# Keys as rows with a ones column beside the values, splitting, softmax and lists in one program, and fillers and down weights sent during the last blocks

## The chip, the core and the metric

The kernel runs on one core of a Trainium2 chip. The metric is the time on the device in microseconds. TensorE (PE) multiplies matrices, VectorE (DVE), ScalarE (ACT) and GpSimd (POOL) work on tiles of 128 partitions in on-chip memory, and the sync engine (SP) and GpSimd issue transfers. The engines run their own queues in order and meet at semaphores.

## The reference

A graph layer on 6250 nodes of 256 features and 200,000 edges, sorted by target. With xn the normalised x:

```python
deg = segment_sum(ones, dst) + 1;  dinv = rsqrt(deg)        # with self loops
h = xn @ W_gnn
gnn = prelu(segment_sum(h[src] * dinv[src] * dinv[dst], dst) + self loop + b_gnn)
q, k, v = split(xn @ W_qkv)                 # 4 heads of 32
k = softmax(k, over the nodes)
mix = (q * 32**-0.5) @ (k.T @ v, per head) @ W_out + b_out
x = x + gnn + mix
x = x + moe(layernorm(x))                   # 8 experts of 512, the best 2 by gate, softmax of the two
```

## The kernel before

Nodes are 49 blocks of 128 (the last has 106). The kernel is a row of programs, each with one queue per engine; the next begins when all engines have ended the one before.

- **First program.** x comes in, rows are normalised (L326), turned by TensorE (L377) and multiplied with the weights (`products`, L363 to L369): the features h, the values as rows and the keys as columns (L369 has the weight as stationary operand and the block as moving one). ScalarE copies h to `x_all` and values and keys to `kv_all` (L343, L344). The turned block is sent to HBM (`spill`, L386) for later. 35 blocks (`SPLIT`) are projected here; among them TensorE counts degrees with one-hot products (L525), and at the end it makes the degree table (L541).
- **Second program.** h times dinv is split in three bfloat16 parts, block by block: the first part by ScalarE (L886, `first_part`), the rest by VectorE (L812, into `rest_buf` of seven blocks), the second part by VectorE (L802), the third by GpSimd (L844). GpSimd gathers the edge list of each block with an indirect transfer (L755), 21 of the 49 here. Meanwhile ScalarE and TensorE project the last 14 blocks, two in each seventh of seven blocks. VectorE takes the greatest key of all (L807 to L829).
- **Third program** (a conditional one between them runs nothing for these inputs). Exponentials of the keys as columns less the one greatest key (L1071), four blocks at a time; TensorE turns them (L1146), VectorE copies them (L1083), TensorE multiplies with the values (L1154) and with a column of ones (L1156). GpSimd gathers the other 28 lists. VectorE splits the lists into low digit and key for both halves of the partitions (L1090 to L1101, `split_lists`), TensorE folds the halves with a matrix `fold` (L1165, `stack`), VectorE keeps them (L1107). At the end come the context and the mixing weight (L1122 to L1190).
- **Fourth program, block steps 0 to 49.** In step s TensorE multiplies the adjacency of block s with the three parts of all 49 blocks (L1477, 147 products), builds the next block's adjacency between them from one-hot tiles (L1434, hot tiles by VectorE L1327, copied by ScalarE L1291), and finishes block s-1: `mixed` (L1445) needs x and the turned block from HBM (`load_block`, L1051 and L1052, two buffers); VectorE makes residual, normal, gate choice and the row's slot in its expert's region (L1338 to L1399); GpSimd scatters the normalised row twice to `x_rows` (L1279). The sync queue stores the block (L1253), waits for this store to land, and loads block s+1 into the same buffer.
- **Experts, same program.** After step 49 the sync queue sends the eight down weights (L1262), into the memory of the parts; then, when the counts are known (VectorE's plan, L1637 to L1655), one filler of 128 rows to the end of each expert's region (L1560); and when fillers, scatters and stores have landed, it loads the 105 tiles of 128 rows (L1571). TensorE turns a tile (L1707), multiplies up (L1718) and down (L1727); GpSimd adds the result to the output with an indirect transfer (L1587).

## Time and profile before

| what | value |
|---|---|
| median of 3 runs | 1748.61 us (1748.13 to 1749.4) |
| profiled execution | 1745.28 us, its span 1743.7 us |
| busy in the span | TensorE 1624.3 us (93%), VectorE 1088.7, ScalarE 680.8, GpSimd 402.0 |
| mean granted TensorE clock | 0.957 of full speed |
| first program | to about 131.5 us |
| second and third program | to 278.2 us |
| block steps | 278.2 to about 1315 us |
| experts | first tile on TensorE at 1334.03 us, end at 1743.7 us |

Times in rows are us from the span's start. A row of the timeline has start, duration, engine, line and operation, and in square brackets how long the engine was idle before it and whose work released it. The granted clock is 1.0 at 2.4 GHz and 0.5 at 1.2 GHz.

### The profile page before, as it was taken

To read this page: it belongs to the slowest core of one execution; us is meant where nothing else is said; L and a number is where in the kernel's file an instruction comes from. 1 tells how busy PE (TensorE), PEld (TensorE's weight loads), DVE (VectorE), ACT (ScalarE), POOL (GpSimd) and SP (SyncE) were. 2 spreads that over 40 slices of the span, in tenths; PEclk is the share of its full clock that TensorE was granted. 3 is DMA by queue.
4 is the path that set the end of the run, shared out by engine and by line. 5 is a ranking of instruction groups with operands and counts; after the bars stand their busy time and mean duration, and the time that the engine had idled before them with its cause. 6 is when DMAs were issued, how large, how long until landed. Compare 5 with 4: busy or idle time off the path is not lost.

```text
span 1743.7 us, 46982 instructions
## 1 busy us (share of the span) xinstructions
PE 1624.3 (93%) x15196; PEld 1465.6 (84%) x15197; DVE 1088.7 (62%) x3021; ACT 680.8 (39%) x1687; POOL 402.0 (23%) x374
## 2 busy tenths in 40 slices
PE   5985497999999999999999999999994999999996
PEld 4875496888888888888888888888883999999996
DVE  6677677666666666666666666666643555445453
ACT  3535512433343333343333443434322444444442
POOL 3217560011111111111111111111111444444443
PEclk9997757999999999999999999999996999999998
DMA  7101014001000100000010111000005444444441
GB/s 245 52 27 38 28 30 145 26 31 33 33 33 30 36 30 30 30 30 30 30 33 33 33 32 34 30 30 30 31 28 162 71 70 69 72 68 67 72 71 27
DMA packets 81479, 88.62 MB, mean 51 GB/s; under 512 B 11413, under 2 KB 75026, under 8 KB 81286
## 3 DMA queue, kind: packets, MB, share of 16 engines
q1 hardware_dynamic: 58022, 56.25, 11.0%
q0 software_dynamic: 23408, 31.77, 9.5%
q8 instruction: 25, 0.41, 0.1%
q14 instruction: 24, 0.20, 0.0%
HBM read 47.32 MB, written 42.40 MB: 51 GB/s over the span
## 4 chain that ended last, share of the span: by engine, by line
PE 79%; DMA 2%; DVE 1%; issue 1%; SPq 1%; POOL 0%; POOLq 0%; ACT 0%; DVEq 0%
PE psum_all L1477 46%; PE psum_all L1718 10%; PE psum_all L1727 10%; PE psum_all L1434 8%; PE psum_all L1445 2%; DMA out<-kv_region 2%; PE psum_all L1707 1%; PE psum_all L1460 1%; PE psum_all L1453 1%; PE psum_all L1446 1%; DVE kv_region L1327 1%; SPq L1559 0%; SPq L1560 0%; POOL out L1587 0%; DMA x_rows<-kv_region 0%
## 5 line engine op out<-in xcount | busy, mean ns | idle before, releaser
L1477 PE MATMUL psum_all<-r_region,kv_region 128*128 128x256 bf16 x7203 | 913.9, 272 | 0.0
L1477 PEld LDWEIGHTS psum_all<-r_region,kv_region 128*128 128x128 bf16 x7203 | 662.6, 98 | 71.5 <-issue 0.2
L1291 ACT CAST kv_region<-psum_all 128x490 bf16<-128x490 f32 (+1 forms) x637 | 357.9, 563 | 620.7 <-PE psum_all L1434 620.5
L1279 POOL DMA_INDIRECT x_rows<-wk,slot_i x98 | 123.2, 1257 | 917.9 <-DVE slot_i L1399 893.9
L1327 DVE TENSOR_TENSOR kv_region<-iota_lo,lists 128x1024 bf16<-128x1024 bf16 x392 | 270.1, 689 | 17.0 <-PE psum_all L1434 7.7
L1434 PE MATMUL psum_all<-kv_region 128*128 128x98 bf16 x3136 | 250.6, 209 | 4.4 <-DVE kv_region L1327 4.1
L1434 PEld LDWEIGHTS psum_all<-kv_region 128*128 128x128 bf16 x3136 | 211.8, 98 | 20.8 <-DVE kv_region L1327 6.6
L1587 POOL DMA_INDIRECT out<-kv_region x105 | 164.7, 1569 | 251.4 <-DMA out<-kv_region 147.9
L1327 DVE TENSOR_TENSOR kv_region<-iota_key,lists 128x784 bf16<-128x784 bf16 x392 | 219.2, 559 | 0.0
L1718 PE MATMUL psum_all<-kv_region 128*128 128x128 f32 x1680 | 206.4, 276 | 0.0
L1727 PE MATMUL psum_all<-r_region,kv_region 128*128 x840 | 198.5, 379 | 0.0
L1718 PEld LDWEIGHTS psum_all<-kv_region 128*128 128x128 f32 x1680 | 197.6, 193 | 0.1
L1610 ACT ACTIVATE kv_region<-psum_all,kv_region 128x128 f32<-128x128 f32 x420 | 120.2, 369 | 138.3 <-PE psum_all L1718 138.3
L1727 PEld LDWEIGHTS psum_all<-r_region,kv_region 128*128 128x128 f32 x840 | 151.7, 190 | 16.3
L1664 DVE COPY kv_region<-g_region 128x1024 f32 x105 | 72.9, 694 | 91.7 <-issue 53.2
L1370 DVE TENSOR_TENSOR gate<-psum_all,gate_bc 128x8 f32<-128x8 f32 x49 | 8.2, 167 | 177.0 <-PE psum_all L1460 177.0
L1679 DVE TENSOR_TENSOR kv_region<-psum_all,g_region 128x256 f32<-128x256 f32 x105 | 44.6, 425 | 99.6 <-PE psum_all L1727 89.8
L1602 ACT COPY kv_region<-psum_all 128x256 f32<-128x256 f32 x105 | 39.1, 373 | 105.9 <-PE psum_all L1707 105.9
L1391 DVE TENSOR_TENSOR picked<-picked,picks 128x8 bf16<-128x8 bf16 x49 | 8.0, 163 | 97.8 <-PE psum_all L1467 97.8
L363 PE MATMUL psum_all<-io 128*128 128x256 f32 x196 | 59.0, 429 | 2.1 <-ACT io L338 2.1
L377 PE MATMUL psum_all<-ident,io 128*128 128x128 f32 x98 | 22.4, 316 | 35.8 <-ACT io L326 35.7
L1707 PE MATMUL psum_all<-ident,kv_region 128*128 128x128 f32 x210 | 40.7, 276 | 14.9 <-DMA kv_region<-x_rows 14.9
(249 smaller groups left out, 1492.4 us busy)
## 6 DMA issues: line engine op xcount, KB each, us to landing
kv_region<-x_rows SPq DMA_DIRECT2D x105, 129.0 KB, 2.2
io<-xnt SPq DMA_DIRECT2D x49, 128.0 KB, 2.1
r_region<-in_x SPq DMA_DIRECT2D x12, 512.0 KB, 4.6
io<-in_x SPq DMA_DIRECT2D x48, 128.0 KB, 2.0
out<-io SPq DMA_DIRECT2D x48, 128.0 KB, 1.7
xnt<-io POOLq DMA_DIRECT2D x34, 128.0 KB, 2.0
g_region<-in_L_ffn_W SPq DMA_DIRECT2D x8, 512.0 KB, 9.2
r_region<-in_L_ffn_W SPq DMA_DIRECT2D x8, 512.0 KB, 7.3
```

Source lines behind the costliest of these rows:

```text
L363: pe.matmul(ps_hv[r][:, 0:D], x_t[:, k, :], wgnn_sb[:, k, :], start=(k == 0), stop=(k == KC - 1))
L1279: pool.indirect_dma_start(out=x_rows[:, :], in_=x_row[0:n, rb, c, :], in_offset=None, out_offset=bass.IndirectOffsetOnAxis(ap=slot_i[0:n, ...
L1291: act.copy(adj[:, r, :, k * BANK_COLS:k * BANK_COLS + n], ring[:, 0:BLOCKS * BANK_COLS].rearrange("p (i q) -> p i q", q=BANK_COLS)[:, :, 0 ...
L1327: last = dve.tensor_tensor(hot[:, slot, :, :, :], iota[:].unsqueeze(1).to_broadcast([P, UNIT // JN, n, JN]), mine.unsqueeze(2).to_broadcas ...
L1434: last = pe.matmul(ring[:, 0:BLOCKS * BANK_COLS].rearrange("p (i q) -> p i q", q=BANK_COLS)[:, :, 2 * n:2 * n + 2], hot_lo_u[:, slot, at / ...
L1477: last = pe.matmul(ps_am[r][:, 0:D], adj[:, r, i, :], parts[:, i, j, :], start=(i == 0 and j == 0), stop=(i == BLOCKS - 1 and j == PARTS - 1),
L1587: pool.indirect_dma_start(out=out, in_=y_out[:, q % YRING, :], in_offset=None, out_offset=bass.IndirectOffsetOnAxis(ap=x_in[:, q, D:D + 1] ...
L1610: last = act.activation(hid_t[:, r, f, :], ps_up[r][:, f * P:(f + 1) * P], ACT.Relu, bias=b1_st[:, r, f:f + 1])
L1664: dve.tensor_copy(w1_st[:, r, :, :].rearrange("p k f -> p (k f)"), w1_sb[:, bass.ds(e, 1), :, :].rearrange("p a k f -> p (a k f)"))
L1707: last = pe.transpose(ps_ft[r][:, n * P:(n + 1) * P], x_in[:, q, n * P:(n + 1) * P], ident[:])
L1718: last = pe.matmul(ps_up[r][:, f * P:(f + 1) * P], w1_st[:, r, n, f * P:(f + 1) * P], x_in_t[:, r, n, :], start=(n == 0), stop=(n == KC - 1))
L1727: last = pe.matmul(ps_dn[r][:, 0:D], hid_t[:, r, f, :], row(w2_sb[:, bass.ds(e, 1), f, :]), start=(f == 0), stop=(f == FC - 1))
```

## The change

It does these things:

- Keys are made as rows like the values, so values and keys are one product of 256 columns. A block in `kv_all` is 257 words: keys, values and a one.
- The softmax takes the greatest key per column over the rows (`column_tops`, `top_of_all`, `top_row`), which is then reduced to the one greatest key; VectorE subtracts it in place (`less`), ScalarE takes the exponential in place (`exponent`), and TensorE multiplies the keys with values and the one in one product of 129 columns (`context`). No turning and no copy of the exponentials is left.
- Splitting, softmax and lists are one program. The first program projects 43 blocks (8 more, around the degree products), the merged one 6 (four in the first seventh, two in the second). The second part is ScalarE's, the third part is VectorE's for odd blocks and GpSimd's for even ones, between its 49 gathers. The list split works on one half, and the fold is gone: `stack` writes the two halves of a bank with 28 products per seventh (64 by 64).
- Loads of blocks 0 and 1 are issued at the end of the merged program.
- Fillers are sent in step 46 (`FILL_AT` = 45), from where each expert's rows stand ahead of block 45: 640 rows for each of 8 experts, enough to cover all rows that may follow. GpSimd's scatter of block 45 waits for all of them. The down weights are sent during step 48, each when the last product on its memory is through.

```diff
+AFTER_COUNT = 9
 SPLIT = BEFORE_COUNT + 2 * SECTIONS + AFTER_COUNT
...
+FILL_AT = BLOCKS - 4
...
-                for k in range(KC):
-                    last = pe.matmul(ps_hv[r][:, D + P:D + 2 * P], wqkv_sb[:, k, HID:2 * HID],
-                                     x_t[:, k, :], start=(k == 0), stop=(k == KC - 1))
+                    last = pe.matmul(ps_hv[r][:, D:2 * D], x_t[:, k, :], wqkv_sb[:, k, HID:3 * HID],
+                                     start=(k == 0), stop=(k == KC - 1))
                 last.then_inc(s_hv, 1)
...
+        def column_tops(dve, c):
+            to = (c + 1) * SEVENTH if c < 6 else BLOCKS - 1
+            dve.wait_ge(s_kept, to)
+            dve.tensor_reduce(top7[:, c, :], kv_all[:, c * SEVENTH:to, key_at].rearrange("p b n -> p n b"),
+                              AX_X, ALU.max).then_inc(s_top, 1)
...
-                over_blocks(pe, body, SPLIT - AFTER_COUNT, SPLIT)
+                over_blocks(pe, body, SPLIT - AFTER_COUNT, SPLIT - AFTER_COUNT + 4)
...
+                over_blocks(pe, body, SPLIT - AFTER_COUNT + 4, SPLIT - AFTER_COUNT + 6)
                 pe.wait_ge(s_deg, 3)
                 pe.matmul(psum[7][:, 0:1], ones[:], flag[:, 3:4], start=True, stop=True).then_inc(s_deg, 1)
+                over_blocks(pe, body, SPLIT - AFTER_COUNT + 6, SPLIT)
...
+                for c in range(2):
+                    column_tops(dve, c)
...
+                for c in range(2, EARLY_TOPS):
+                    column_tops(dve, c)
...
+        Z_OPS = 5
+        PROJECT = [4, 2, 0, 0, 0, 0, 0]
...
+        quads_of = {2: range(0, 7), 3: range(7, QUADS + 1)}
...
+                def rest(b):
+                    n = b % SEVENTH
+                    dve.wait_ge(s_hi, b + 1)
+                    if b % 2 == 1:
+                        wait(dve, s_low_even, (b - SEVENTH) // 2 + 1)
+                    dve.scalar_tensor_tensor(out=rest_buf[:, n, :], in0=x_all[:, b, :], scalar=dinv[:, b:b + 1],
+                                             in1=parts[:, b, 0, :], op0=ALU.mult, op1=ALU.subtract
+                                             ).then_inc(s_rest, 1)
+
+                def low_odd(b):
+                    dve.wait_ge(s_mid, b + 1)
+                    dve.tensor_tensor(parts[:, b, 2, :], rest_buf[:, b % SEVENTH, :], parts[:, b, 1, :], ALU.subtract)
...
+                def less(n):
+                    m, those = quad_rows(n)
+                    dve.wait_ge(s_toprow, 2)
+                    keys = kv_all[0:m, those, key_at]
+                    dve.tensor_tensor(keys, keys, ps_top[0:m, P:2 * P].unsqueeze(1).to_broadcast(
+                        [m, keys.shape[1], P]), ALU.subtract).then_inc(s_less, 1)
...
+                def split_lists(c):
+                    mine = slice(c * SEVENTH, (c + 1) * SEVENTH)
...
+                    dve.tensor_scalar(lo_i, ell[:, mine, :], P - 1, None, ALU.bitwise_and).then_inc(s_z, 1)
+                    dve.tensor_scalar(hi_i, ell[:, mine, :], 6, -2, ALU.arith_shift_right,
+                                      ALU.bitwise_and).then_inc(s_z, 1)
+                    dve.tensor_tensor(inside, iota_k[:].unsqueeze(1).to_broadcast([P, SEVENTH, SLOTS]),
+                                      deg_m[:, mine].unsqueeze(2).to_broadcast([P, SEVENTH, SLOTS]),
+                                      ALU.is_lt).then_inc(s_z, 1)
+                    dve.wait_ge(s_z, Z_OPS * c + 3)
+                    dve.tensor_tensor(z_lists[:, 0, :, :], lo_i, inside, ALU.mult).then_inc(s_z, 1)
+                    dve.scalar_tensor_tensor(out=z_lists[:, 1, :, :], in0=hi_i, scalar=half_k[:, 0:1], in1=inside,
+                                             op0=ALU.add, op1=ALU.mult).then_inc(s_z, 1)
...
+                for c in range(7):
+                    for n in range(SEVENTH):
+                        b = c * SEVENTH + n
+                        rest(b)
+                        if b % 2 == 0 and b > 0:
+                            low_odd(b - 1)
+                        if c == 2 and n == 1:
+                            top_row()
+                    if c == 1:
+                        for d in range(EARLY_TOPS, 7):
+                            column_tops(dve, d)
+                        top_of_all()
+                    for q in quads_of.get(c, ()):
+                        less(q)
+                    if c == 5:
+                        dve.wait_ge(s_c, 1)
+                        dve.tensor_copy(wq_t.rearrange("p k n -> p (k n)"), ps_b[:, 0:D]).then_inc(s_cev, 1)
+                        dve.wait_ge(s_c, 2)
+                        dve.tensor_copy(ctx_mt, ps_a[:, 0:P]).then_inc(s_cev, 1)
+                    if c == 6:
+                        dve.wait_ge(s_c, 3)
+                        dve.tensor_copy(ctx_w, ps_a[:, P:P + D]).then_inc(s_cev, 1)
+                    if c >= 3:
+                        keep_lists(c - 3)
...
+                def low_even(b):
...
-                                       row(parts[:, bass.ds(b, 1), 1, :]), ALU.subtract).then_inc(s_low, 1)
-
...
+                                       ALU.subtract).then_inc(s_low_even, 1)
...
-                    low_part(b, b % SEVENTH)
+                for b in range(BLOCKS):
                     gather_lists(pool, b)
-                for b in range(EARLY_LISTS, BLOCKS):
-                    low_part(b, b % SEVENTH)
+                    if b % 2 == 0:
+                        low_even(b)
...
+                def first_part(b):
                     act.wait_ge(s_kept, b + 1)
-                    wait(act, s_rest, b if isinstance(c, int) and c == 6 else b - 1)
...
+                    wait(act, s_rest, b if b >= 6 * SEVENTH else b - 1)
...
+                def second_part(b):
+                    act.wait_ge(s_rest, b + 1)
+                    act.copy(parts[:, b, 1, :], rest_buf[:, b % SEVENTH, :]).then_inc(s_mid, 1)
+
+                def exponent(q):
+                    m, those = quad_rows(q)
+                    act.wait_ge(s_less, q + 1)
+                    keys = kv_all[0:m, those, key_at]
+                    act.activation(keys, keys, ACT.Exp).then_inc(s_exp, 1)
+
+                for c in range(7):
+                    for n in range(SEVENTH):
+                        if n < PROJECT[c]:
+                            b = FIRST_OF[c] + n
+                            body(b, b % 2, (b - 1) % 4)
+                            if b == BLOCKS - 1:
+                                turned(b, 0, b % 4)
+                                keep(b - 1, 1)
+                                keep(b, 0)
+                        b = c * SEVENTH + n
+                        first_part(b)
+                        if b > 0:
+                            second_part(b - 1)
+                    for q in quads_of.get(c - 1, ()):
+                        exponent(q)
+                second_part(BLOCKS - 1)
...
+                def stack(c):
+                    pe.wait_ge(s_z, Z_OPS * (c + 1))
+                    wait(pe, s_listed, c)
+                    for j in range(2):
+                        for n in range(SEVENTH):
+                            for h in range(2):
+                                at = slice(h * NODE_PAIRS, (h + 1) * NODE_PAIRS)
+                                last = pe.matmul(ps_stack[j][at, n * NODE_PAIRS:(n + 1) * NODE_PAIRS],
+                                                 z_lists[at, j, n, :], ident_b[at, at], start=True, stop=True)
+                    last.then_inc(s_stack, 1)
+
+                def context(n):
+                    m, those = quad_rows(n)
+                    pe.wait_ge(s_exp, n + 1)
+                    for b in range(BLOCKS)[those]:
+                        last = pe.matmul(ps_c[:, 0:P + 1], kv_all[0:m, b, key_at], kv_all[0:m, b, value_at],
+                                         start=(b == 0), stop=(b == BLOCKS - 1), skip_group_check=True)
+                    last.then_inc(s_ctx, 1)
+
...
+                pe.transpose(ps_top[:, 0:P], top, ident[:]).then_inc(s_toprow, 1)
+                pe.wait_ge(s_top, 11)
+                pe.transpose(ps_top[:, P:2 * P], top_bc, ident[:]).then_inc(s_toprow, 1)
+                stack(0)
+                for q in quads_of[2]:
+                    context(q)
+                stack(1)
+                for q in quads_of[3]:
+                    context(q)
+                stack(2)
+                pe.wait_ge(s_cm, 1)
+                pe.transpose(ps_a[:, 0:P], ctx_m, ident[:]).then_inc(s_c, 1)
...
+                if isinstance(b, int) and b == FILL_AT:
+                    sp.wait_ge(s_fillat, 1)
+                    for e in range(EXPERTS):
+                        to = sp.value_load(fill_i[0:1, e:e + 1], min_val=0, max_val=EXPERTS * REGION - FILL_ROWS)
+                        sp.dma_start(x_rows[bass.ds(to, FILL_ROWS), :].rearrange("(a p) n -> p a n", p=P),
+                                     filler.unsqueeze(1).to_broadcast([P, FILL_ROWS // P, ROW])
+                                     ).then_inc(s_filled, 16)
...
+                    for e in range(EXPERTS):
+                        sp.wait_ge(s_used, e + 1)
+                        sp.dma_start(w2_sb[:, e, :, :], w2[e].rearrange("(f p) d -> p f d", p=P)).then_inc(s_w2, 16)
 
...
                 pool.wait_ge(s_slot, b * SLOT_OPS + SLOT_OPS)
                 pool.wait_ge(s_copy, b + 1)
+                if isinstance(b, int) and b == FILL_AT:
+                    pool.wait_ge(s_filled, EXPERTS * 16)
...
+                if isinstance(b, int) and b == FILL_AT:
+                    dve.tensor_copy(fill_i[:], place[0:1, 2, :]).then_inc(s_fillat, 1)
...
+                        if isinstance(s, int) and s == BLOCKS - 1 and i in LAST_USE:
+                            last.then_inc(s_used, 1)
...
-            for n in range(EXPERTS):
-                to = sp.value_load(per_i[0:1, 2, n:n + 1], min_val=0, max_val=EXPERTS * REGION - P)
-                sp.dma_start(x_rows[bass.ds(to, P), :], filled).then_inc(s_filled, 16)
             for r in range(2):
...
             sp.wait_ge(s_plan, PLAN)
```

## Rows read from the trace of the kernel before

**Rows 1.** The page's chain that ended last, shares of the span by engine.

```profile
PE 79%; DMA 2%; DVE 1%; issue 1%; SPq 1%; POOL 0%; POOLq 0%; ACT 0%; DVEq 0%
```

**Rows 2.** The windows view: stretch, length, engines' busy us, granted clock, DMA.

```profile
133.28:278.20 144.92, 97.53 (x568) 87.93 (x568) 104.54 (x206) 53.60 (x125) 84.40 (x99) 0.72 0.11 29
```

**Rows 3.** Timeline, VectorE, both boundaries: start, duration, engine, line, work.

```profile
133.28 0.19 DVE L783 TENSOR_SCALAR dinv<-deg 128x49 f32<-128x49 f32 x1 [1.82 <-issue]
...
278.20 0.69 DVE L1327 TENSOR_TENSOR kv_region<-iota_lo,lists 128x1024 bf16<-128x1024 bf16 x1 [0.65 <-PEq L1055]
```

**Rows 4.** The gap before the experts: timeline, chain, and L1279 in the block loop.

```profile
1303.29 2.78 PE L1477 MATMUL psum_all<-r_region,kv_region 128*128 128x256 bf16 x24
...
1318.14 1.55 POOL L1279 DMA_INDIRECT x_rows<-wk,slot_i  x1 [0.30 <-issue]
...
1318.85 9.95 SPq L1560 DMA_DIRECT2D x_rows<-kv_region  x8
...
1328.46 2.55 DMA x_rows<-kv_region
...
1334.03 0.69 PE L1707 MATMUL psum_all<-ident,kv_region 128*128 128x128 f32 x2 [14.53 <-DMA kv_region<-x_rows]
...
L1279 POOL DMA_INDIRECT x_rows<-wk,slot_i x86: 968/1164/1382, 412.7 to 1288.4; - x86
...
DMA to landing us min/median/max: 2.6/2.9/4.1
```

**Rows 5.** Timeline, TensorE: one projection block, and the degree products.

```profile
58.44 0.38 PE L377 MATMUL psum_all<-ident,io 128*128 128x128 f32 x2
...
58.66 1.03 PE L363 MATMUL psum_all<-io 128*128 128x256 f32 x4
...
59.52 0.61 PE L366 MATMUL psum_all<-wk,io 128*128 128x128 f32 x4
...
60.41 0.38 PE L377 MATMUL psum_all<-ident,io 128*128 128x128 f32 x2
...
125.45 3.65 PE L541 MATMUL psum_all<-g_region 64*128 64x49 f32 x16 [4.53 <-DVE flag L711]
```

**Rows 6.** Timeline, ScalarE and VectorE in the last seventh of the splitting.

```profile
207.14 0.51 ACT L886 ACTIVATE r_region<-r_region,dinv 128x256 bf16<-128x256 f32 x1
...
208.01 0.48 DVE L812 SCALAR_TENSOR_TENSOR g_region<-r_region,dinv 128x256 f32 x1 [1.86 <-ACT r_region L886]
...
208.89 0.51 ACT L886 ACTIVATE r_region<-r_region,dinv 128x256 bf16<-128x256 f32 x1
```

**Rows 7.** Lines by form, 131 to 215 us: busy us, mean ns, idle before.

```profile
L844 POOL TENSOR_TENSOR r_region<-g_region,r_region 128x256 bf16<-128x256 f32 x49 | 34.9, 719 | 20.5 <-DVE r_region L802 20.1
...
L802 DVE CAST r_region<-g_region 128x256 f32 x42 | 24.8, 601 | 0.0
...
L812 DVE SCALAR_TENSOR_TENSOR g_region<-r_region,dinv 128x256 f32 x42 | 22.3, 538 | 16.0 <-POOL r_region L844 9.3 <-ACT r_region L886 6.3
...
L755 POOL DMA_INDIRECT g_region<-src_pad,ptr_i x21 | 20.6, 979 | 3.3 <-issue 3.3
```

**Rows 8.** Lines by form, 215 to 278 us, and a stack in the timeline.

```profile
L1071 ACT ACTIVATE g_region<-kv_region,kmax 128x512 f32<-128x512 f32 x12 | 8.6, 721 | 30.7 <-PE psum_all L1146 30.5
...
L1101 DVE SCALAR_TENSOR_TENSOR g_region<-g_region 128x448 bf16<-128x448 int32 x14 | 8.1, 616 | 0.0
...
270.92 0.93 PE L1165 MATMUL psum_all<-fold,g_region 128*128 128x64 bf16 x14 [2.76 <-DVE g_region L1101]
```

**Rows 9.** Timeline around step 46, the up weights' issue, and the spare fillers' window.

```profile
1265.26 0.17 DVE L1399 TENSOR_REDUCE slot_i<-place 128x2 int32<-128x16 f32 x1
...
1288.04 1.03 PE L1445 MATMUL psum_all<-mix_w,io 128*128 128x256 f32 x4
...
284.00 5.50 SPq L1244 DMA_DIRECT2D g_region<-in_L_ffn_W  x8
...
278.50:284.00 5.50, 3.43 (x34) 2.58 (x35) 5.50 (x11) 2.89 (x6) 0.10 (x2) 0.50 0.45 149
```

416 lines of the change are left out of this document (136 added, 280 removed).

## The prediction

> **What bounds the kernel now.** I read the page's chain first. It is TensorE for 79% of the span [rows 1], and nearly all of that is the adjacency product and the expert tiles, which the change leaves as they are. So the question is where TensorE is not the chain. The windows view gives two such stretches. Between 133.3 and 278.2 us TensorE is busy 97.5 of 144.9 us at a mean granted clock of 0.72 and VectorE 104.5 us [rows 2]: two short programs in which ScalarE, VectorE, GpSimd and TensorE hand small pieces to each other. The first (splitting the scaled features in three bfloat16 parts, with the last 14 projections) starts at 133.28; block building starts at 278.20, 144.9 us later [rows 3]. The second stretch is the gap from TensorE's last adjacency product (1303.29 + 2.78 = 1306.07) to its first expert tile (1334.03) [rows 4]. There a reader sees the order on the sync queue: eight down weight loads, then eight fillers (1318.85, 9.95 us of issuing), and only then the first tile load, which has to wait for the last filler to land (1328.46 + 2.55).
>
> **Projection products.** Values and keys are now one product of 256 columns with the block as stationary operand. Today's four instructions of 256 columns take 59.52 - 58.66 = 0.86 us, the two groups of four with 128 columns 60.41 - 59.52 = 0.89 us [rows 5]. Swapping 0.89 for 0.86 over 49 blocks is 1.5 us at most, and less where TensorE waits. I count 0. A block takes 60.41 - 58.44 = 1.97 us.
>
> **Eight more blocks in the first program.** Today TensorE falls idle 4.53 us ahead of 125.45, at 120.9, when it has done its last body [rows 5]. Three more bodies of 1.97 us end at 126.8. The sixteen degree products take 3.65 us at the cold clock, after an idle wait [rows 5]; on a busy TensorE I take half, 1.8 us. With the 0.3 us product behind them that is 128.9; two more blocks to 132.8, a small product 0.5, two more to 137.3. VectorE's four column maxima of 896 elements (an estimate of 1.1 us each, by a pass over 448 at 0.62 [rows 8]) lie inside these blocks. ScalarE's last copy adds 0.5: the program ends near 137.8. Today VectorE starts the second one at 133.28 after 1.82 us idle, so the first ended at 131.46 [rows 3]. **Term 1: +6.4 us.** The second program starts at 139.7. Bounds: +4 (everything hidden) to +9 (degree products cold, waits between).
>
> **The merged program**, in us from its start T. The pace is set by the exchange first part (ScalarE), rest (VectorE), second part (now ScalarE). In today's last seventh first to rest is 208.01 - 207.14 = 0.87 us and rest to the next first 0.88 us [rows 6]. The new order is first(b), second(b-1), and first(b) needs only rest(b-2). So two blocks cost 0.87 + 0.88 + 0.33 (a copy's pitch on ScalarE, an estimate from the 0.51 of a first part) = 2.08 us, 1.04 per block. VectorE needs 0.48 [rows 6] plus half a subtraction, whose nearest rows are GpSimd's 0.72 for the same work and VectorE's own 0.54 for the rest [rows 7]: 0.7 to 0.85, hidden. In the last seventh first(b) still needs rest(b-1): 1.75 us per block.
> - Start, as today: projections begin at +2.1. Seventh 0: four blocks of projection on ScalarE (four passes, 1.7 us) plus 0.88 each, three at 1.05, and 2 us because TensorE is cold here (mean clock 0.72 [rows 2]): 15.4. To 17.5.
> - Seventh 1: two projections and the drain of the last one (about 5 us through both engines), 7 blocks: 15. To 32.5. Three column maxima and their join, 4.6 us on VectorE: 37.
> - Seventh 2: seven blocks, about 0.9 us ahead: 6.5, the top row 0.5, seven subtractions of 512 elements at 0.62 pitch 4.5, one list split. The split loses two of seven passes; a pass over 448 elements with two inputs is 0.62 us, about 0.5 in pitch [rows 8]. Three of them, two simpler ones at 0.33 and the wait between are 2.3 us. To 51.
> - Seventh 3: 6.5 + six subtractions 3.5 + lists copied out (two casts as L1101's size, 1.1) + split 2.3: 64.5. The exponentials (13 x 0.72 [rows 8] and a table load) run on ScalarE while VectorE does this.
> - Seventh 4: 6.5 + 3.4 + wait for the last context product and its scaling 2: 76.5. Seventh 5: 6.5 + 0.7 + 3.4: 87. Seventh 6: 7 x 1.75 less the head start, 11.5, + 0.4 + 3.4: 102.5.
> - Tail: two more splits and three copies out, each pair with TensorE between. A stack is now 28 products of half the rows; fourteen take 0.93 us today [rows 8], so 1.7 us; with mix_w the tail is 15.5. **End at T + 118.**
>
> GpSimd is not later: 49 gathers at 0.98 + 0.3 and 25 subtractions at 0.72 [rows 7] are 81 us, and the last gather is asked for only at about 100. With 0.6 to the first build the new distance is 118.6, against 144.9. **Term 2: -26.3 us.** Bounds: VectorE's busy time alone, 49 x 0.48 + 24 x 0.5 + 7.6 + 4.6 + 16 + 7.7 + 7 = 78, plus 17 for projections and tail that nothing hides: -50 and 95; and the exchange nowhere overlapped, below.
>
> **The gap before the experts.** Fillers and down weights leave the sync queue. What is left ends last at the scatter of block 48: its second issue starts at 1318.14 and takes 1.55 us, beside the weight transfers; in the block loop such an issue has a median of 1.16 us [rows 4]. With the first one 0.4 us shorter the second starts at 1317.7 and lands 2.9 later (median [rows 4]): 1320.6. VectorE's plan is ready a little before. Today TensorE starts 1334.03 - 1331.01 = 3.0 us after the last filler has landed [rows 4], the tile load between. So 1320.6 + 3.0 = 1323.6 against 1334.03. **Term 3: -10.4 us** (-8 if the scatter lands late, -11.5 if early). The down weights need the last adjacency step: the eighth is free at product 21 of 49, about 8 us in, and 4.2 MB at the 331 GB/s worked out below are 13 us from the first, inside its 18 us.
>
> **The fillers in step 46.** Each is now 640 rows, 8 x 660 KB = 5.3 MB. Slots of block 45 are known at 1265.26; step 48 starts at 1288.04 [rows 9], and needs block 48, whose load is queued on the sync engine behind the fillers, block 46's store and its landing. Transfer: 149 GB/s at a busy share of 0.45 [rows 9] is 331 GB/s, 16 us. Issue: today a filler of 128 rows costs 9.95 / 8 = 1.24 us with its register load [rows 4]; up weights of 256 rows 5.50 / 8 = 0.69 [rows 9]. Extended to 640 rows: 1.7 plus 0.9, 2.6 us, 21 us for eight. From 1266.5 (a register load after the slots) the last is issued at 1287, store and load take 4 to 5: 1291 to 1292. **Term 4: +3 us**; 0 if the issue doesn't grow with rows (then 1283 + 4.5 is just in time), +8 at 3.3 us each. GpSimd waits for them too, but its scatter is next needed 3.5 us into step 48.
>
> **Sum:** +6.4 - 26.3 - 10.4 + 3 = -27.3 us. The profiled execution would go from a span of 1743.7 (1745.3 with what lies around it) to 1716; the median of the runs, 1748.6, to 1721.
>
> **A page's rule.** VectorE's rest took 0.48 us in the last seventh and 0.54 on average, and its one-input cast of the same 256 elements 0.60, more than the rest with its two [rows 6, 7]. The Trainium skill, SBUF - State Buffer, "SBUF: two separate sides", says that these two engines share a port pair as an exclusive lock: an operation of VectorE with two SBUF inputs, or in a two-port mode, and a GpSimd operation that reads SBUF block each other in full. By that rule 25 subtractions of GpSimd now fall among VectorE's rests, odd subtractions and splits, nearly all with two inputs; the rows show such stretching, so it is a rival.
>
> **Rivals.**
> - Lock: each of the 25 subtractions holds VectorE for its 0.72 us [rows 7], 18 us, none hidden: 1739. For it: the 0.60 of the cast. Against: VectorE has 0.3 us of slack per block, and the casts that suffered most move to ScalarE. Chance 0.10.
> - The exchange isn't overlapped: 36 blocks at 1.75 instead of 1.05 cost 25 us: 1746, within 0.2%. For it: the last seventh today. Against: there the wait is for the rest just before. 0.07.
> - VectorE-bound: half of the waits I count vanish: 1709, all of them 1698. 0.12.
> - The other side, slower: the fillers hold up block 48. If 640 rows cost five times today's 1.24 us, eight take 50 us, block 48 lands at 1321 instead of 1288, 33 us late, and terms 1 to 3 (-30.3) are gone: about 1751 to 1755. It decides from about 6.6 us per filler. Against: most of the 1.24 is the register load. 0.06.
> - The change does less than it says in the gap: some other wait (the landing of the scatters, 4.1 instead of 2.9) holds it: 1723. Inside the forecast.
>
> **Numbers.** The forecast, 1712 to 1732, has 0.61. With 0.12 below it, 0.10 near 1739, 0.07 near 1746, 0.06 above and 0.04 for anything else, a range of 1704 to 1739 leaves out some 0.2. A measurement of this kernel tells from no change what is beyond 0.2%, 3.5 us: faster 0.89, same 0.05, slower 0.06.
>
> **What would show it.** The first program ends near 137.8 and building starts near 258; rests come in pairs 2.1 us apart and 1.75 apart in the last seventh; TensorE is idle about 17 us between the last adjacency product and the first tile; step 48 begins late by the fillers' overrun and no other step does. I am wrong if the merged program takes over 145 us, if VectorE's subtractions stretch beside GpSimd's, or if a step in the block loop waits over 8 us for its load.

## The result, and the profile after

The changed kernel takes **1723.78 us** in the median (1723.43 to 1724.57), the kernel before 1748.37 beside it; the ratio is 0.9855, 95% interval 0.9843 to 0.9867. The forecast was 1721.0 with a range of 1704 to 1739. The profiled executions have spans of 1743.7 and 1722.3, 21.4 us apart. The medians are 24.6 apart, since the profiled execution of before was 3 us quicker than its own median. The places below are worked out against the 21.4.

| stretch | before | after | change | forecast |
|---|---|---|---|---|
| start of the second program | 133.28 | 146.26 | +13.0 | +6.4 |
| from there to the first build | 144.92 | 109.16 | -35.8 | -26.3 |
| builds and steps up to step 48 on time | 1009.84 | 1009.31 | -0.5 | 0 |
| step 48: wait for its block, cold clock behind it | 0 | 7.0 | +7.0 | +3 |
| last adjacency product to first expert tile | 27.96 | 21.76 | -6.2 | -10.4 |
| experts to the end | 409.67 | 410.81 | +1.1 | 0 |

The end is near the forecast by luck in part: two misses of opposite sign, +6.6 and -9.5 us, lie beside two smaller ones of +4 each. In spans the forecast of -27.3 missed by 5.9 us; in medians it missed by only 2.8, because the span of before that it started from was a quick one.

**The first program**, timeline of the changed kernel (start, duration, engine, line, work), to be held against [rows 3, 5]:

```profile
40.97 2.07 PE L503 MATMUL psum_all<-lists,ones 1*128 1x512 f32 x2 [6.01 <-DMA lists<-in_L_ffn_bias]
...
71.66 1.05 PE L517 MATMUL psum_all<-lists 128*64 128x512 bf16 x4
...
135.96 0.28 PE L552 MATMUL psum_all<-flag,ones 128*128 128x1 f32 x2
...
141.12 1.03 PE L365 MATMUL psum_all<-wk,io 128*128 128x256 f32 x4
...
146.26 0.19 DVE L809 TENSOR_SCALAR dinv<-deg 128x49 f32<-128x49 f32 x1 [9.46 <-issue]
```

The same two places before, and the windows view from 40 to 45 us of both kernels, first before, then after (engines' busy time, granted clock, DMA share, GB/s):

```profile
39.45 1.12 PE L500 MATMUL psum_all<-lists,ones 1*128 1x512 f32 x2 [2.67 <-DMA lists<-in_L_ffn_bias]
...
68.41 1.05 PE L514 MATMUL psum_all<-lists 128*64 128x512 bf16 x4
...
40.00:45.00 5.00, 5.00 (x25) 4.43 (x24) 4.53 (x21) 0.95 (x4) 0.54 (x1) 0.69 0.14 53
```

```profile
40.00:45.00 5.00, 4.04 (x11) 2.77 (x12) 4.69 (x19) 0.37 (x1) 0.00 (x0) 0.50 0.03 12
```

The reader is to see three things. The count begins at 71.66 instead of 68.41, 3.3 us late: TensorE had been idle for 6.0 us ahead of the bias products instead of 2.7, and works at the lower level of its clock (0.50, 1.2 GHz) afterwards. TensorE's last product ends at 142.15, where the forecast had 137.3 (with the 3.3: 140.6); behind the small product at 135.96 there are three more blocks. And from there to the next program are 4.1 us, not 1.9.

**The merged program**, windows view and timeline, to be held against [rows 2, 3, 6]:

```profile
146.26:255.42 109.16, 43.66 (x381) 36.19 (x381) 80.87 (x160) 54.84 (x142) 68.39 (x75) 0.64 0.11 29
...
180.45:228.27 47.82, 17.31 (x185) 15.93 (x185) 45.83 (x92) 28.61 (x69) 37.76 (x41) 0.64 0.09 19
```

```profile
169.26 0.48 DVE L831 SCALAR_TENSOR_TENSOR g_region<-r_region,dinv 128x256 f32<-128x256 f32 x1 [5.51 <-ACT r_region L972]
...
173.75 4.75 DVE L385 TENSOR_REDUCE lists<-kv_region 128x128 f32<-128x896 f32 x3
...
229.38 0.48 DVE L831 SCALAR_TENSOR_TENSOR g_region<-r_region,dinv 128x256 f32<-128x256 f32 x1 [0.30 <-ACT r_region L972]
...
230.50 0.48 DVE L831 SCALAR_TENSOR_TENSOR g_region<-r_region,dinv 128x256 f32<-128x256 f32 x1 [0.64 <-ACT r_region L972]
...
255.42 0.69 DVE L1319 TENSOR_TENSOR kv_region<-iota_lo,lists 128x1024 bf16<-128x1024 bf16 x1 [4.14 <-PEq L1085]
```

VectorE is busy 80.9 of 109.2 us. In the first two sevenths it stands still for most of the time, in one piece 5.5 us for the last projection. From the third to the sixth seventh (second row) it is busy 45.8 of 47.8 us: there it sets the pace itself. In the last seventh it waits again, and the rests are 1.12 us apart (229.38, 230.50), not 1.75.

**Step 46 to 48 and the gap**, timeline, to be held against [rows 4, 9]. The last two rows of the first group are L1243's landings and the windows view while the fillers move; the last row of the second is L1271's, for the two scatters of block 48:

```profile
1242.69 12.38 SPq L1243 DMA_DIRECT2D x_rows<-kv_region  x8
1255.11 1.30 SPq L1234 DMA_DIRECT2D out<-io  x1
1264.50 0.33 SPq L776 DMA_DIRECT2D io<-in_x  x1
...
1269.51 2.07 PE L1439 MATMUL psum_all<-mix_w,io 128*128 128x256 f32 x4 [4.62 <-DMA io<-xnt]
...
DMA to landing us min/median/max: 4.7/7.9/9.4
...
1243.91:1264.70 20.79, 20.79 (x226) 18.53 (x224) 11.07 (x35) 8.18 (x16) 0.00 (x0) 1.00 0.98 258
```

```profile
1286.95 2.78 PE L1471 MATMUL psum_all<-r_region,kv_region 128*128 128x256 bf16 x24
...
1301.55 1.54 POOL L1271 DMA_INDIRECT x_rows<-wk,slot_i  x1 [0.31 <-issue]
...
1309.32 8.49 SPq L1561 DMA_DIRECT2D kv_region<-x_rows  x8
...
1311.49 0.69 PE L1696 MATMUL psum_all<-ident,kv_region 128*128 128x128 f32 x2 [8.57 <-DMA kv_region<-x_rows]
...
DMA to landing us min/median/max: 5.0/5.9/6.8
```

The fillers are out after 12.38 us, 1.55 each, but they land over 21.4: the last is issued at 1254.7 and a landing takes up to 9.4. The DMA engines are busy (0.98) and move 258 GB/s. Then the store of block 46 is issued at 1255.11, and the load of block 48, which needs that store landed, only at 1264.50. Without the wait the step would start at 1264.73, 20.82 us (the length of a step) after the one before. It starts at 1269.51, 4.8 late, at half the clock (its first products take 2.07 us, step 47's 1.03), and its products take 20.2 us instead of 18.0: 7.0 us in all.

### The profile page after: what moved, and what is told of

The parts are those of the page before. It is cut to its first block, busy times and chain, and to the rows that moved or that the text cites. A ratio compares the mean times of both kernels' runs of the same rounds, so it can differ in the third digit from the quotient of the medians.

```text
span 1722.3 us, 46098 instructions
## 1 busy us (share of the span) xinstructions
PE 1587.5 (92%) x14953; PEld 1419.4 (82%) x14954; DVE 1072.4 (62%) x2979; ACT 692.9 (40%) x1736; POOL 389.3 (23%) x358
## 4 chain that ended last, share of the span: by engine, by line
PE 79%; DMA 3%; DVE 1%; SPq 1%; issue 1%; POOL 0%; POOLq 0%; ACT 0%; DVEq 0%
PE psum_all L1471 45%; PE psum_all L1707 10%; PE psum_all L1716 10%; PE psum_all L1428 8%; PE psum_all L1439 3%; DMA out<-kv_region 2%; PE psum_all L1696 1%; PE psum_all L1454 1%; PE psum_all L1447 1%; PE psum_all L1440 1%; DMA out<-io 1%; DVE kv_region L1319 1%; SPq L1242 0%; DMA x_rows<-wk,slot_i 0%; DMA io<-xnt 0%
## 5 line engine op out<-in xcount | busy, mean ns | idle before, releaser
L1271 POOL DMA_INDIRECT x_rows<-wk,slot_i x98 | 122.3, 1248 | 925.0 <-DVE slot_i L1393 860.9
L1439 PE MATMUL psum_all<-mix_w,io 128*128 128x256 f32 x196 | 52.5, 392 | 4.6 <-DMA io<-xnt 4.6
L362 PE MATMUL psum_all<-io 128*128 128x256 f32 x196 | 54.9, 405 | 0.6 <-ACT io L338 0.6
L781 POOL DMA_INDIRECT g_region<-src_pad,ptr_i x49 | 49.5, 1010 | 16.2 <-issue 10.6
```

The source lines that it names most:

```text
L362: pe.matmul(ps_hv[r][:, 0:D], x_t[:, k, :], wgnn_sb[:, k, :], start=(k == 0), stop=(k == KC - 1))
L1271: pool.indirect_dma_start(out=x_rows[:, :], in_=x_row[0:n, rb, c, :], in_offset=None, out_offset=bass.IndirectOffsetOnAxis(ap=slot_i[0:n, ...
L1439: pe.matmul(ps_am[r][:, D:2 * D], xt_ld[:, r, k, :], mix_w[:, k, :], start=(k == 0), stop=False)
```

## The experiments

Each kernel is the changed one with one thing different, unless said otherwise; times are medians, and the ratio is against the kernel before on the same chip. The runs were on several chips: of two kernels the difference by ratios and the one by medians lie up to 1.5 us apart.

**Fillers behind block 48's load** (and so of 512 rows, since fewer blocks remain).

```
-FILL_AT = BLOCKS - 4
+FILL_AT = BLOCKS - 3
```

> One thing changed in the changed kernel: the eight fillers start one step later, behind the load of block 48 (and are 512 rows instead of 640, since fewer blocks remain). Theory A (the trace of the changed kernel): block 48's load waited for the store of block 46 that stood behind 5.3 MB of fillers in the DMA queues, and cost TensorE 4.6 us idle and about 2.3 us of half clock behind it. With no load behind the fillers TensorE has no idle before step 48, and the gap before the experts stays at 21.8 us: 1723.8 - 7 = about 1717. Theory B (the fillers' bytes only move the wait): the scatters of blocks 46 and 47 and the down weights now stand behind the fillers, the buffer of block 48's rows comes free late, and the time stays within 2 us of 1723.8.

Measured: 1723.2 us (ratio 0.9859, 0.9839 to 0.9879). Theory B. Timeline:

```profile
1263.69 10.86 SPq L1243 DMA_DIRECT2D x_rows<-kv_region  x8
...
1284.48 0.96 POOL L1271 DMA_INDIRECT x_rows<-wk,slot_i  x1 [38.75 <-DMA x_rows<-kv_region]
...
1292.45 0.69 PE L1447 MATMUL psum_all<-ident,wk 128*128 128x128 f32 x2 [9.68 <-DVE wk L1356]
```

Step 48 starts on time (1264.75), but GpSimd gets to block 46's scatter only at 1284.48, when the fillers have landed, the buffer of block 48's rows comes free late, and TensorE waits 9.7 us for them where it waited 4.2. The stall has moved and kept its price within the noise.

**Fillers back behind the plan.**

```
-                if isinstance(b, int) and b == FILL_AT:      (sync queue, step 46)
...
+            sp.wait_ge(s_plan, 1)                            (sync queue, experts)
+            for n in range(EXPERTS):
...
+                sp.dma_start(x_rows[bass.ds(to, P), :], filled).then_inc(s_filled, 16)
```

> The changed kernel with the fillers back behind the plan (eight of 128 rows), down weights still during step 48. Theory A: step 48 starts with no wait (-7.0 against the changed kernel), and the gap before the experts grows from 21.8 to about 25 us (fillers issued in 9.95 us from the plan's first value on, 2.5 us landing, then the load): 1723.8 - 7 + 3 = about 1720. Theory B (the prediction's sizes: 3 us for the stall, 10.4 us for the gap): 1723.8 - 3 + 8 = about 1729.

Measured: 1718.25 us (0.9829, 0.9812 to 0.9846). Theory A. Timeline:

```profile
1293.55 9.83 SPq L1543 DMA_DIRECT2D x_rows<-kv_region  x8
...
1306.04 4.12 SPq L1554 DMA_DIRECT2D kv_region<-x_rows  x4
...
1308.07 0.69 PE L1690 MATMUL psum_all<-ident,kv_region 128*128 128x128 f32 x2 [11.34 <-DMA kv_region<-x_rows]
```

The gap (TensorE's last adjacency product ends at 1283.56) is 24.5 us, 2.7 more than with early fillers, and step 48 has no wait. **The early fillers cost some 5 us net:** 5.5 by the medians, 4.5 by the ratios, 7.0 - 2.7 = 4.3 by these two places of the profiles.

**Fillers and down weights both where they were.**

```
+            sp.wait_ge(s_ah, BLOCKS)                         (after the steps)
...
             for e in range(EXPERTS):
-                sp.wait_ge(s_used, e + 1)
                 sp.dma_start(w2_sb[:, e, :, :], ...).then_inc(s_w2, 16)
```

> The changed kernel with fillers and down weights both where they were before, so that only the merged program and the projection are new. Theory A: no wait before step 48 (-7.0), the gap back at 28.0 us (+6.2): 1723.8 - 0.8 = about 1723, so that the early fillers and weights together bring nothing. Theory B (the prediction's terms 3 and 4): they bring 7.4 us, and without them the kernel takes about 1731.

Measured: 1723.43 us (0.9860, 0.9840 to 0.9880). Theory A. The early down weights are worth 1723.4 - 1718.3 = 5.2 us, the early fillers take as much, and terms 3 and 4 together brought 0 instead of the 7.4 forecast. All of the gain is that of the merged program with the eight blocks moved ahead of it.

**Fillers from two queues**, on the kernel with fillers behind the plan.

```
-            for n in range(EXPERTS):                         (sync queue)
+            for n in range(EXPERTS // 2):                    (sync queue)
...
+            for n in range(EXPERTS // 2, EXPERTS):           (ScalarE's queue)
```

> The kernel with the fillers behind the plan (1718.25 us), but ScalarE's queue issues four of the eight. Theory A (the eight issues of 1.23 us each hold the first tile's load: issued from 1293.55 to 1303.38, landed by 1306.0, while the last scatter has landed at about 1302.6): fillers are out in 4.9 us, the scatter's landing ends the wait, and the first tile comes 3.2 us earlier: about 1715. Theory B (the scatters' landing or the landing of the fillers' bytes sets it anyway): within 1 us of 1718.25.

Measured: 1717.14 us (0.9822, 0.9807 to 0.9836), 1.1 less than with one queue. Nearer to theory B. Timeline, and the landings of the two last scatters:

```profile
1291.92 3.77 ACTq L1600 DMA_DIRECT2D x_rows<-kv_region  x4
...
1293.80 1.54 POOL L1261 DMA_INDIRECT x_rows<-wk,slot_i  x1 [0.31 <-issue]
...
1304.03 4.76 SPq L1554 DMA_DIRECT2D kv_region<-x_rows  x5
...
DMA to landing us min/median/max: 6.8/8.2/9.5
```

The fillers are out at 1295.7, 3.8 us after their first issue instead of 9.8. But the first load waits till 1304.03, and the last scatter, issued from 1293.80 on, lands after 9.5 us, at 1303.3: in this gap the scatter's landing ends last. It has grown too, from 8.3 us with one queue, and so took part of the gain.

**One block behind the count, fourteen projected in the merged program.**

```
-AFTER_COUNT = 9
+AFTER_COUNT = 1
-        PROJECT = [4, 2, 0, 0, 0, 0, 0]
+        PROJECT = [7, 7, 0, 0, 0, 0, 0]
```

> The changed kernel with one projection block behind the count instead of nine; the merged program projects all fourteen in its first two sevenths. Theory A (ScalarE bounds the first two sevenths: per projected block 0.61+0.37+0.37+0.38 us and 0.53+0.40 us for the split, 2.65 us for each of fourteen): the merged program starts about 13 us earlier (its start at 133.3 to 134) and its second seventh ends some 37 to 39 us in instead of 27.5: 1723.8 - 13 + 10 = about 1721. Theory B (TensorE and the handshakes bound them, 3.5 us a block as in the first blocks of the changed kernel's merged program, where TensorE runs at half clock): some 49 us in, 1723.8 - 13 + 21 = about 1732.

Measured: 1728.24 us (0.9884, 0.9864 to 0.9904), 4.5 slower. The windows are the first two sevenths, then two rows of the first program's end:

```profile
138.57:163.00 24.43, 23.72 (x99) 18.46 (x100) 7.28 (x21) 19.23 (x56) 11.54 (x13) 0.83 0.21 60
163.00:178.00 15.00, 12.66 (x60) 9.97 (x60) 3.94 (x8) 12.26 (x37) 6.79 (x9) 1.00 0.29 87
```

```profile
132.92 3.33 DVE L385 TENSOR_REDUCE lists<-kv_region 128x128 f32<-128x896 f32 x2
...
138.57 0.19 DVE L807 TENSOR_SCALAR dinv<-deg 128x49 f32<-128x49 f32 x1 [1.83 <-issue]
```

The two sevenths take 38.5 us (the next maxima begin at 177.07) instead of 27.5, theory A's number. Its cause isn't shown: in the first window TensorE is busy 23.7 of 24.4 us at a clock of 0.83, ScalarE 19.2. And the program starts only 7.7 us earlier instead of 13, since the column maxima, hidden under nine projections in the changed kernel, now stand ahead of its end. The move of eight blocks is worth 4.5 us.

**All low-part subtractions on VectorE** (so the rest waits for GpSimd no more).

```
-                        if b % 2 == 0 and b > 0:
+                        if b > 0:
                             low_odd(b - 1)
-                    if b % 2 == 0:                           (GpSimd)
-                        low_even(b)
```

> The changed kernel with all 49 low-part subtractions on VectorE, so that GpSimd has only the gathers in the merged program. In the changed kernel VectorE's operations are longer than undisturbed there (the rest 0.57 us in the mean against 0.48, a split's comparison 0.76 against 0.62). Theory A (the two engines' element-wise work holds each other up, a softer form of the prediction's lock rival): the stretch, about 8 us in all, goes; 25 subtractions of 0.42 come to VectorE, 18 of them in stretches where it has no idle time (+7.6): about 1724, with a mean rest of 0.48. Theory B (the stretch comes from the gathers' issue): it stays, and the time is about 1731. Theory C (no stretch worth speaking of on the path, VectorE is not the bound): within 1 us of 1723.8 with the rest's mean unchanged.

Measured: 1720.5 us (0.9838, 0.9825 to 0.9852), 3.3 faster. Lines by form in the merged program (busy us, mean ns, idle before), first of the changed kernel, then of this one:

```profile
L831 DVE SCALAR_TENSOR_TENSOR g_region<-r_region,dinv 128x256 f32<-128x256 f32 x49 | 27.6, 570 | 18.3 <-ACT r_region L972 18.1
L936 POOL TENSOR_TENSOR r_region<-g_region,r_region 128x256 bf16<-128x256 f32 x25 | 18.9, 755 | 10.8 <-ACT r_region L977 10.5
...
L867 DVE TENSOR_TENSOR g_region<-iota_k,deg_m 128x448 f32<-128x448 f32 x7 | 5.3, 764 | 0.0
```

```profile
L829 DVE SCALAR_TENSOR_TENSOR g_region<-r_region,dinv 128x256 f32<-128x256 f32 x49 | 23.5, 479 | 15.1 <-ACT r_region L969 15.1
L835 DVE TENSOR_TENSOR r_region<-g_region,r_region 128x256 bf16<-128x256 f32 x49 | 20.4, 416 | 0.0
...
L865 DVE TENSOR_TENSOR g_region<-iota_k,deg_m 128x448 f32<-128x448 f32 x7 | 4.3, 615 | 0.0
```

Theory A in its mechanism, and a better end than it gave. The stretch is gone, though all 49 gathers are still issued by GpSimd, so it was the subtractions. The rests lose 49 x 0.091 = 4.5 us, the comparisons 7 x 0.15 = 1.0, one of the list split's other passes 1.5; with this the 25 subtractions come nearly free: VectorE's busy time is 80.2 us instead of 80.9. VectorE's waits for ScalarE fall from 18.1 to 15.1, and these 3 us are most of what the program gains. From its start to the first build the program takes 105.7 us, not 109.2.

**The lists' copies on ScalarE.**

```
-                    if c >= 3:                               (VectorE)
-                        keep_lists(c - 3)
+                        if n == 3 and 3 <= c < 6:            (ScalarE)
+                            keep_lists(c - 3)
```

> The changed kernel with 13 of the 14 copies of the finished lists (0.615 us each in the mean, 8.0 us, behind waits of 2.6 us) on ScalarE instead of VectorE. Theory A (VectorE's row of work sets the merged program's end from the column maxima on): the program is 8 to 10 us shorter, about 1715. Theory B (the exchange of ScalarE and VectorE sets the pace in the last sevenths, and ScalarE's copies come in between): at most 3 us shorter, 1721 to 1724.

Measured: 1726.4 us (0.9872, 0.9856 to 0.9888), 2.6 slower; neither theory. Timeline:

```profile
210.33 0.97 ACT L973 CAST lists<-psum_all 128x448 bf16<-128x448 f32 x2 [2.15 <-PE psum_all L1034]
...
211.73 0.49 DVE L831 SCALAR_TENSOR_TENSOR g_region<-r_region,dinv 128x256 f32<-128x256 f32 x1 [3.26 <-ACT r_region L963]
```

ScalarE stands 2.15 us at the copy, because TensorE still has the context products ahead of that stack, and VectorE then stands 3.26 us for ScalarE's next first part. Work taken from the bounding engine went to the one that it waits for. From its start to the first build the program takes 109.9 us instead of 109.2, so this accounts for a part of the 2.6 us only; where the rest arises wasn't found.

**Column maxima folded element-wise.**

```
-                        for d in range(EARLY_TOPS, 7):
-                            column_tops(dve, d)
+                    dve.tensor_tensor(wide, kv_all[:, 28:35, key_at], kv_all[:, 35:42, key_at], ALU.max)
+                    dve.tensor_tensor(wide[:, 0:6, :], wide[:, 0:6, :], kv_all[:, 42:48, key_at], ALU.max)
```

> The changed kernel with the three late column maxima (4.75 us), the join (0.29) and the last reduction (1.66) done as element-wise maxima of whole block groups in place of reductions over a stride: 896, 768, 106x128 and 512 elements and the last reduction. Theory A (a strided reduction takes 1.9 ns an element, an element-wise maximum about 1.05): 0.98 + 0.85 + 0.29 + 0.57 + 1.66 = 4.35 in place of 6.7, so 1721.4. Theory B (it is the number of elements that counts, whatever the form): 1.73 + 1.49 + 0.29 + 1.0 + 1.66 = 6.2, so 1723.3.

Measured: 1723.89 us (0.9857, 0.9839 to 0.9874), no change. Timeline:

```profile
174.68 1.55 DVE L842 TENSOR_TENSOR g_region<-kv_region 128x896 f32<-128x896 f32 x1
...
178.19 1.67 DVE L853 TENSOR_REDUCE g_region<-g_region 128x128 f32<-128x896 f32 x1
```

The five operations take 5.1 us instead of 6.7 and the program is 0.8 us shorter, less than the runs can tell. A fold of 768 elements takes 0.96 us, a reduction over the stride 1.49; the first fold's 1.55 lies beside a subtraction of GpSimd.

**The first program's last store by SyncE.**

```
-                over_blocks(pool, lambda b, r: spill(pool, s_spill, b, r), 0, SPLIT - 1)
+                over_blocks(pool, lambda b, r: spill(pool, s_spill, b, r), 0, SPLIT - 2)
+                spill(sp, [None, s_spill_end], SPLIT - 2, 1)
```

> The changed kernel with the first program's last store of a turned block (block 41) issued by SyncE instead of GpSimd, whose last one is then that of block 40, some 2 us earlier. In the changed kernel TensorE ends the first program at 142.15 and the next starts at 146.26, while with one block behind the count VectorE ended it and the next followed in 1.83. Theory A (what keeps the boundary open is GpSimd, whose last store was issued at 140.42): the next program starts about 2 us earlier, 144.2, and the time is about 1722. Theory B (it is the time from TensorE's last product on, whatever GpSimd does): start at 146.3, time within 1 us of 1723.8.

Measured: 1719.77 us (0.9840, 0.9827 to 0.9854), 4.0 faster. Theory A. Timeline:

```profile
139.93 1.03 PE L366 MATMUL psum_all<-wk,io 128*128 128x256 f32 x4
...
142.41 0.19 DVE L811 TENSOR_SCALAR dinv<-deg 128x49 f32<-128x49 f32 x1 [6.81 <-issue]
```

From TensorE's end (140.96) to the next program are 1.45 us, not 4.1: 2.7 us were GpSimd's. With its last store near the end, its first instruction of the next program comes after 4.17 us of idle time in all ten kernels that have it so, and after 3.96 here; whether the 1.45 that are left are still GpSimd's isn't told apart. By the ratios the gain is 2.6 us. The other 1.2 us were already there at the count (70.47 instead of 71.66) and are of the kind that the next experiment is about.

**Keys and values as two products again, both as rows.**

```
-                    last = pe.matmul(ps_hv[r][:, D:2 * D], x_t[:, k, :], wqkv_sb[:, k, HID:3 * HID], ...)
...
+                        last = pe.matmul(ps_hv[r][:, D + at:D + at + P], x_t[:, k, :],
+                                         wqkv_sb[:, k, HID + at:HID + at + P], ...)
```

> The changed kernel with keys and values of a projected block as two products of 128 columns for each half of the input again (both as rows), in place of one of 256. Theory A (the prediction's nought for the merged products): the free pace goes from 1.95 back to 1.97 us a block, at most 1 us later in all: 1724 to 1725. Theory B (in the changed kernel's first program the merged products bring TensorE to its wait for the bias rows earlier, it idles 5.4 to 6 us there instead of 2.7, and its clock is at half in what follows): the idle time before the bias products is back at about 3 us, the count starts about 2 us earlier, and the time is about 1722 in spite of the slower products.

Measured: 1723.73 us (0.9864, 0.9849 to 0.9879): no change in the median, with runs from 1720.7 to 1725.9. Timeline of the profiled execution, whose span is 1719.0:

```profile
40.17 1.12 PE L504 MATMUL psum_all<-lists,ones 1*128 1x512 f32 x2 [1.81 <-DMA lists<-in_L_ffn_bias]
...
69.12 1.05 PE L518 MATMUL psum_all<-lists 128*64 128x512 bf16 x4
...
143.98 0.19 DVE L810 TENSOR_SCALAR dinv<-deg 128x49 f32<-128x49 f32 x1 [9.55 <-issue]
```

In this execution it went as theory B says: 1.8 us idle ahead of the bias products, these at full clock, the count 2.5 us sooner. The median shows none of it. Whether the idle time differs from run to run isn't told by one profile a kernel; it is left open.

**All that helped, without and with the store by SyncE.** Fillers behind the plan from two queues, early down weights, subtractions on VectorE, folded maxima; then the last store as well.

> All that helped together: fillers behind the plan from two queues, down weights during step 48, all low-part subtractions on VectorE, the late column maxima folded. If the gains add: 1717.1 - 3.3 (subtractions) - 1.6 to 2.1 (maxima, 5.09 measured against 6.76, less the stretch of the first by GpSimd's subtraction) = about 1712. If they overlap (ScalarE or the last stack sets the end of the merged program once VectorE has less to do): 1714 to 1716.

> The kernel of all that helped (1713.2 us) with SyncE issuing the first program's last store as well. If the boundary's 2.7 us (142.15 to 146.26 in the changed kernel, 140.96 to 142.41 with SyncE's store) add to the rest: 1710.5. If they are taken up elsewhere (the merged program's first sevenths wait for TensorE's projections anyway): 1713.

Measured: 1713.17 us (0.9800, 0.9787 to 0.9814) and **1708.29 us** (0.9768, 0.9755 to 0.9781). The gains add; the store by SyncE brings 4.9 here instead of 2.7 (alone it brought 4.0). The last kernel beats the changed one by 15.5 us and the kernel before by 40. Its building starts at 246.25 instead of 255.42.

## Why the prediction came near, and where its steps failed

The result lay in the forecast's range, and the largest part of the gain is where it was put. But of its signs, the first program ended 4.3 us late (142.15, not 137.8), the rests of the last seventh were 1.12 us apart, not 1.75, and from TensorE's last adjacency product to its first tile passed 21.8 us, not some 17.

**Term 1, eight more blocks: +13.0 instead of +6.4.** The pace of a block (1.95 us) and the hiding of the maxima held. The sum counts three, two and two more blocks, which are seven; the eighth costs 1.95 us, of which smaller pieces counted too high (0.5 for the small product, 0.5 for ScalarE's last copy) give back 0.9. Two more things were not in it. The count began 3.3 us late. The merged products were counted at 0 or a small gain, and in all twelve profiles with the merged products TensorE idled 4.3 to 7.1 us ahead of the bias products, where it idled 2.7 before, and these took 2.07 us instead of 1.12, at half clock. That the merged products are the cause is borne out by the one profile with split ones (1.8 us idle), not by the medians. And the boundary cost 4.1 us instead of 1.9, because GpSimd's last store now lies near the program's end; that is shown by moving the store.

**Term 2, the merged program: -35.8 instead of -26.3.** Three pieces were put too high: the first two sevenths with their projections by 5.0 us (27.5 instead of 32.5), the tail by 4.1 (11.4 instead of 15.5), and the last seventh by 3.8. Only for the last is the reason known, the exchange. Its 0.88 us from rest to the next first part [rows 6] was taken for a handshake; in that row ScalarE was copying a projection block between the two. Free of that the way is 229.96 - 229.38 = 0.58 us, the pace 1.12 us and not 1.75, and the seventh with its lists took 11.7 us instead of 15.5. The four sevenths before it came near, 47.8 instead of 50, but not by the mechanism: the sum let the exchange set the pace and held VectorE hidden, and VectorE was busy 45.8 of the 47.8 us, for seven rests in the sixth seventh 5.8 us (217.55 to 223.3) instead of 6.5. Against all this stand the maxima, 6.7 instead of 4.6 (the 1.1 us for a reduction over a stride came from an operation without one: 1.73), and the last boundary, 4.1 instead of 0.6. In the kernel before such a wait stood one program earlier, 212.48 to 215.42, where the general path is passed over; in the changed kernel that place lies directly ahead of the blocks. That this is what costs 4.1 is read from the two traces and wasn't tried.

**The lock rival** had 0.10 and 18 us. The Trainium skill, SBUF - State Buffer, "SBUF: two separate sides", has VectorE and GpSimd hold a shared port pair exclusively, a loser waiting in full. The trace agrees where two meet (changed kernel; a rest takes 0.48 us alone):

```profile
219.62 1.12 DVE L831 SCALAR_TENSOR_TENSOR g_region<-r_region,dinv 128x256 f32<-128x256 f32 x1 [0.22 <-ACT r_region L972]
...
219.77 0.68 POOL L936 TENSOR_TENSOR r_region<-g_region,r_region 128x256 bf16<-128x256 f32 x1
```

This rest is longer by 0.64 us, about the whole subtraction. But not every subtraction met a rest: the rests' mean is 0.570 us with GpSimd's subtractions and 0.479 without them, with the gathers still running. In all VectorE's operations were stretched by some 7 us (rests 4.5, comparisons 1.0, one other pass 1.5), not 18. Moving the subtractions to VectorE brought 3.3 us of time net, which is not the stretch's own price, as VectorE then has them to do. The forecast's own condition "I am wrong if VectorE's subtractions stretch beside GpSimd's" was met by the rests and hardly by the subtractions: VectorE's own takes 0.436 against 0.416.

**Term 3, the gap: -6.2 instead of -10.4.** The order on the sync queue went as told. But the last scatter was given the loop's landing of 2.9 us [rows 4]; here it lands in 6.8, and that is the 3.9 us that the term missed by. The rival "some other wait" named this wait and gave it 4.1. The trace of the kernel before had the size at this very place: its two last scatters land after 7.0 and 8.8 us. The stretched issue of 1.55 us was laid to the weight transfers; it is 1.54 without any beside it (1.57 for the first of the two), so that was no cause.

**Term 4, the fillers: +7.0 instead of +3.** Two sizes were wrong and nearly cancel. Issue was put at 2.6 us a filler, 21 for eight, and measures 1.55, 12.4. The transfer was put at 16 us, from a rate of 331 GB/s worked out from up weights [rows 9], and took 21.4, at 258 GB/s with busy DMA engines. So the transfer was the limit and not the issue, and with the forecast's own 16 us there would have been no wait. The store of block 46, issued behind 5.3 MB in the same queue, lands with them, after 9.4 us where a store usually takes 1.7, and the loads behind it take 5.0 until TensorE starts. This makes 4.8 us; the rest is a cost that the sum did not have: after 4.6 us of idle time TensorE works at its lower clock, which takes another 2.2 us in step 48. The gain of term 3 and the price of term 4 cancel, as the kernel with the old tail shows.

## What to carry to other kernels

A transfer that is sent early has two prices, its issue and its bytes; look for the next load that stands behind its bytes with a deadline, because a small store in between was as late as all the bytes ahead of it. A transfer rate is best taken from a transfer of the same kind: 331 GB/s from one became 258 in the other. Before a gap between two instructions is taken for a handshake, look at what the waiting engine does in it. And when work is taken from the bounding engine, give it to one that the bounding engine doesn't wait for: the same VectorE was helped by getting work back from GpSimd and hurt by giving work to ScalarE.

## What the runs showed of the hardware

- A filler of 640 rows (645 KB) is issued in 1.55 us and one of 128 rows in 1.24 [rows 4]: issue grows by a quarter for five times the size. Both include the register work between two issues.
- Where GpSimd's last store lay near a program's end, its first instruction of the next one came 4.17 us after it in ten kernels (3.96 and 3.97 in two).
- VectorE's maximum over a stride takes 1.73 us for 896 elements and 1.49 for 768; an element-wise maximum of 768 takes 0.96.
- The scatters of the last block take 1.54 to 1.57 us to issue in every run, whatever stands beside them; in the loop of the changed kernel 1.26 and a landing of 2.9. The last of them lands after 6.7 to 7.0 us in the kernels that send the fillers early, and after 8.3 to 9.6 where fillers are sent beside it. Why it is longer than in the loop even with nothing beside it wasn't found.
